# Quantised attention: scores in two pairs of banks and two single banks, singles left first, stacks turned behind them

### What does this kernel compute?

```python
q = _fq_sym(q * scale, axis=-1)         # integers times one scale for each row
k = _fq_sym(k, axis=-1)
v = _fq_sym(v, axis=2)
attn = softmax(einsum('bhqd,bhkd->bhqk', q, k), axis=-1)
attn = _fq_unsigned(attn, axis=-1)      # round(255 * attn / row maximum)
out = einsum('bhqk,bhkd->bhqd', attn, v)
return out @ Wp + bp
```

### Which lines change?

A block's four banks are now one pair (keys 0 to 1023), in banks 0 and 1 or 2 and 3 by turns, and two single banks, 4 and 5, which every block uses. ScalarE leaves the singles first, then the pair; TensorE refills each single as soon as its exponent is written. The pair of the next block is written while the present one is still in use. VectorE takes three maxima for a block instead of two, and the maxima of the singles come last, before the bias. A stack is turned directly behind the singles, ahead of the values; ScalarE copies it out before it waits for the bias, ahead of all three exponents, and a scale tile is taken before the next pair's maximum.

```diff
--- before.py
+++ after.py
@@ -203,10 +203,10 @@
         qa_rv = at("qa_rv", WA + 35.5625, [P, FT])
         qa_sm = at("qa_sm", WA + 35.625, [P, 2, HEADS])
         qa_nsq = at("qa_nsq", R + 16, [P, TT, HEADS])
-        qa_mx = at("qa_mx", R + 16.5, [P, 2, TT, 2])
+        qa_mx = at("qa_mx", R + 16.5, [P, 2, TT, 3])
         qa_m = at("qa_m", R + 16.75, [P, 2, TT])
         qa_nb = at("qa_nb", R + 17, [P, 2, TT])
-        qa_zp = at("qa_zp", R + 17.25, [P, 2, TT, 2])
+        qa_zp = at("qa_zp", R + 17.25, [P, 2, TT, 3])
         qa_z = at("qa_z", R + 17.5, [P, 2, TT])
         qa_rz = at("qa_rz", R + 17.75, [P, TT])
         qa_rzrep = at("qa_rzrep", WA + 36, [P, TT, 4, HD])
@@ -216,7 +216,9 @@
         qa_vl, qa_vl_out = sem("qa_vl"), sem("qa_vl_out")
         qa_v_q, qa_vt, qa_v_made = sem("qa_v_q"), sem("qa_vt"), sem("qa_v_made")
         qa_ints, qa_kt_made = sem("qa_ints"), sem("qa_kt_made")
-        qa_s, qa_max, qa_nb_made, qa_exp = sem("qa_s"), sem("qa_max"), sem("qa_nb_made"), sem("qa_exp")
+        qa_max, qa_nb_made = sem("qa_max"), sem("qa_nb_made")
+        qa_pair_in, qa_single_in = sem("qa_pair_in"), sem("qa_single_in")
+        qa_pair_out, qa_single_out = sem("qa_pair_out"), sem("qa_single_out")
         qa_turned, qa_taken = sem("qa_turned"), sem("qa_taken")
         qa_qrep_made, qa_rzrep_made = sem("qa_qrep_made"), sem("qa_rzrep_made")
         qa_rt_made, qa_pv, qa_oz, qa_rz_made = sem("qa_rt_made"), sem("qa_pv"), sem("qa_oz"), sem("qa_rz_made")
@@ -241,9 +243,11 @@
         qa_uses += [("z0", FT - 1), ("z1", FT - 1)]
         qa_no = {x: i + 1 for i, x in enumerate(qa_uses)}
 
-        def qa_pair(u):
-
-            return psum[:, u % 3 * 2:u % 3 * 2 + 2, :].rearrange("p a b -> p (a b)")
+        QS = 4
+
+        def qa_pair(n):
+
+            return psum[:, n % 2 * 2:n % 2 * 2 + 2, :].rearrange("p a b -> p (a b)")
 
 
 
@@ -594,7 +598,7 @@
                     pe.wait_ge(qa_taken, qa_no[use] - 1)
                 if what == "r":
                     words = qa_r[:, i % 3, :].bitcast(F32)
-                    pe.wait_ge(qa_exp, 2 * i + 2)
+                    pe.wait_ge(qa_pair_out, i + 1)
                     for j in range(4):
                         ins = nc.tensor.transpose(bank(6)[:, j * P:(j + 1) * P], words[:, j * P:(j + 1) * P],
                                                   ident[:, :])
@@ -619,19 +623,27 @@
                                                   ident[:, :])
                 ins.then_inc(qa_turned, 1)
 
-            def qa_scores(u):
-
-                n, c = u // 2, u % 2
+            def qa_score(n, b, k):
+
                 h, t = divmod(n, TT)
-                if t == 0 and c == 0:
-                    pe.wait_ge(qa_taken, qa_no["ka1", h])
-                if u >= 3:
-                    pe.wait_ge(qa_exp, u - 2)
+                return mm(bank(b), qa_qa[:, h % 2, t * P:(t + 1) * P], qa_ka[:, h % 2, k * 512:(k + 1) * 512],
+                          start=True, stop=True)
+
+            def qa_scores_pair(n):
+
+                if n % TT == 0:
+                    pe.wait_ge(qa_taken, qa_no["ka1", n // TT])
+                if n >= 2:
+                    pe.wait_ge(qa_pair_out, n - 1)
                 for j in range(2):
-                    k = (c * 2 + j) * 512
-                    ins = mm(bank(u % 3 * 2 + j), qa_qa[:, h % 2, t * P:(t + 1) * P], qa_ka[:, h % 2, k:k + 512],
-                             start=True, stop=True)
-                ins.then_inc(qa_s, 1)
+                    ins = qa_score(n, n % 2 * 2 + j, j)
+                ins.then_inc(qa_pair_in, 1)
+
+            def qa_scores_single(n, c):
+
+                if n >= 1:
+                    pe.wait_ge(qa_single_out, 2 * (n - 1) + c + 1)
+                qa_score(n, QS + c, 2 + c).then_inc(qa_single_in, 1)
 
             def qa_values(p, part):
 
@@ -648,16 +660,17 @@
 
             for use in qa_uses[:3]:
                 qa_turn(use)
-            qa_scores(0)
+            qa_scores_pair(0)
             for n in range(QT + LAG + 2):
                 if n < QT:
-                    qa_scores(2 * n + 1)
+                    for c in range(2):
+                        qa_scores_single(n, c)
+                if n <= QT and qa_extra(n):
+                    qa_turn(qa_extra(n))
                 if LAG <= n < QT + LAG:
                     qa_values((n - LAG) // 2, (n - LAG) % 2)
-                if n <= QT and qa_extra(n):
-                    qa_turn(qa_extra(n))
                 if n + 1 < QT:
-                    qa_scores(2 * n + 2)
+                    qa_scores_pair(n + 1)
                 if 1 <= n <= QT:
                     qa_turn(("r", n - 1))
             for use in qa_uses[-2:]:
@@ -1017,18 +1030,23 @@
 
             v.tensor_scalar(qa_nsq[:, :, :], qa_sq[:, :, :], -1.0, None, ALU.mult).then_inc(qa_ints, 1)
 
-            def qa_maximum(u):
-
-                n, c = u // 2, u % 2
+            def qa_max_pair(n):
+
                 h, t = divmod(n, TT)
-                dve.wait_ge(qa_s, u + 1)
-                v.tensor_reduce(qa_mx[:, h % 2, t, c:c + 1], qa_pair(u), AX_X, ALU.max).then_inc(qa_max, 1)
+                dve.wait_ge(qa_pair_in, n + 1)
+                v.tensor_reduce(qa_mx[:, h % 2, t, 0:1], qa_pair(n), AX_X, ALU.max).then_inc(qa_max, 1)
+
+            def qa_max_single(n, c):
+
+                h, t = divmod(n, TT)
+                dve.wait_ge(qa_single_in, 2 * n + c + 1)
+                v.tensor_reduce(qa_mx[:, h % 2, t, 1 + c:2 + c], bank(QS + c), AX_X, ALU.max).then_inc(qa_max, 1)
 
             def qa_bias(n):
 
                 h, t = divmod(n, TT)
                 mx = qa_mx[:, h % 2, t, :]
-                dve.wait_ge(qa_max, 2 * n + 2)
+                dve.wait_ge(qa_max, 3 * n + 3)
                 step(v.tensor_reduce(qa_m[:, h % 2, t:t + 1], mx, AX_X, ALU.max))
                 v.tensor_scalar(qa_nb[:, h % 2, t:t + 1], qa_m[:, h % 2, t:t + 1], qa_nsq[:, t, h:h + 1], LN255,
                                 ALU.mult, ALU.add).then_inc(qa_nb_made, 1)
@@ -1043,7 +1061,7 @@
 
             def qa_inverse(h):
 
-                dve.wait_ge(qa_exp, 2 * TT * (h + 1))
+                dve.wait_ge(qa_pair_out, TT * (h + 1))
                 step(v.tensor_reduce(qa_z[:, h % 2, :], qa_zp[:, h % 2, :, :], AX_X, ALU.add))
                 if h >= 1:
                     dve.wait_ge(qa_rzrep_made, h)
@@ -1057,15 +1075,16 @@
                                        bank(6), ALU.mult, ALU.mult).then_inc(qa_taken, 1)
 
             dve.wait_ge(qa_vt, KT)
-            qa_maximum(0)
+            qa_max_pair(0)
             for n in range(QT + 1):
                 if n < QT:
-                    qa_maximum(2 * n + 1)
+                    for c in range(2):
+                        qa_max_single(n, c)
                     qa_bias(n)
-                if n + 1 < QT:
-                    qa_maximum(2 * n + 2)
                 if qa_extra(n) and qa_extra(n)[0][0] == "z":
                     qa_take_z(qa_extra(n)[1], int(qa_extra(n)[0][1]))
+                if n + 1 < QT:
+                    qa_max_pair(n + 1)
                 if n >= 1:
                     qa_take_words(n - 1)
                 if n % TT == 2 and n > TT:
@@ -1370,14 +1389,12 @@
                     dst = qa_ka[:, h % 2, int(what[2]) * 1024:(int(what[2]) + 1) * 1024]
                 s.copy(dst, turn_bank[0:3 * HD, :]).then_inc(qa_taken, 1)
 
-            def qa_exponent(u):
-
-                n, c = u // 2, u % 2
+            def qa_exponent(n, scores, key, i):
+
                 h, t = divmod(n, TT)
-                act.wait_ge(qa_nb_made, n + 1)
-                s.activation(qa_r[:, n % 3, c * 1024:(c + 1) * 1024], qa_pair(u), ACT.Exp,
-                             bias=qa_nb[:, h % 2, t:t + 1], scale=qa_sq[:, t, h:h + 1],
-                             accum_out=qa_zp[:, h % 2, t, c:c + 1]).then_inc(qa_exp, 1)
+                return s.activation(qa_r[:, n % 3, key:key + scores.shape[1]], scores, ACT.Exp,
+                                    bias=qa_nb[:, h % 2, t:t + 1], scale=qa_sq[:, t, h:h + 1],
+                                    accum_out=qa_zp[:, h % 2, t, i:i + 1])
 
             def qa_take_out(hc):
 
@@ -1392,13 +1409,14 @@
             for use in qa_uses[:3]:
                 qa_take_stack(*use)
             for n in range(QT):
-                if n < QT:
-                    if n % 4 == 2 and n >= 10:
-                        qa_take_out((n - 10) // 4)
-                    qa_exponent(2 * n)
-                    if qa_extra(n) and qa_extra(n)[0][0] != "z":
-                        qa_take_stack(*qa_extra(n))
-                    qa_exponent(2 * n + 1)
+                if qa_extra(n) and qa_extra(n)[0][0] != "z":
+                    qa_take_stack(*qa_extra(n))
+                if n % 4 == 2 and n >= 10:
+                    qa_take_out((n - 10) // 4)
+                act.wait_ge(qa_nb_made, n + 1)
+                for c in range(2):
```

(2 more changed lines are left out.)

### What does the profiler show before the change?

How to read it: one execution, slowest core, us unless ns; L and a number is a source line. 1 busy time by engine, 2 the same in 40 slices (tenths; PEclk the granted TensorE clock), 3 DMA queues, 4 the chain that set the end, 5 groups by cost and what they waited for, 6 DMA issues and landing times.

```text
span 2216.0 us, 21763 instructions
## 1 busy us (share of the span) xinstructions
PE 1924.4 (87%) x7536; PEld 972.2 (44%) x7536; DVE 1261.7 (57%) x2542; ACT 918.8 (41%) x1681; POOL 406.1 (18%) x280
## 2 busy tenths in 40 slices
PE   7999999977767667677899987999989999979998
PEld 3466644333333334333444433333324333335885
DVE  1377665767777777777565373455442454432555
ACT  0177701036666666666211131344431444423552
POOL 1000010025565656564210010000000000003000
PEclk9999999977988999989999998999999999989999
DMA  7133300010000000000020101112110111310000
GB/s 271 29 74 82 103 19 0 0 77 0 1 1 1 1 1 1 1 1 1 22 84 0 62 5 43 30 35 68 35 43 0 32 43 33 136 38 0 1 1 38
DMA packets 23996, 78.39 MB, mean 35 GB/s; under 512 B 7504, under 2 KB 7632, under 8 KB 21072
## 3 DMA queue, kind: packets, MB, share of 16 engines
q1 hardware_dynamic: 23888, 77.01, 11.6%
HBM read 43.43 MB, written 2.10 MB: 21 GB/s over the span
## 4 chain that ended last, share of the span: by engine, by line
PE 66%; DVE 18%; ACT 8%; issue 4%; DMA 1%; SPq 1%; POOL 1%; POOLq 0%; DVEq 0%; ACTq 0%
PE psum L483 32%; PE psum L774 11%; DVE qa_mx L1025 5%; ACT qa_r L1378 5%; PE psum L766 4%; PE psum L632 4%; PE psum L540 3%; PE psum L748 3%; PE psum L645 3%; PE psum L520 2%; PE psum L599 2%; DVE qa_words L1041 2%; PE psum L529 2%; ACT qa_ka L1371 1%; DVE x_tok L902 1%
## 5 line engine op out<-in xcount | busy, mean ns | idle before, releaser
L1378 ACT ACTIVATE qa_r<-psum,qa_nb,qa_sq 128x1024 uint8<-128x1024 f32 x256 | 306.8, 1201 | 205.5 <-DVE qa_nb L1033 205.5
L1025 DVE TENSOR_REDUCE qa_mx<-psum 128x1 f32<-128x1024 f32 x256 | 311.8, 1218 | 71.9 <-PE psum L632 71.4
L1585 POOL CAST qa_rt<-qa_words 128x2048 bf16<-128x2048 uint8 x128 | 242.0, 1891 | 250.1 <-DVE qa_words L1041 188.6
L1180 DVE TENSOR_REDUCE ca_mx<-psum 128x1 f32<-128x512 f32 x256 | 173.1, 689 | 200.4 <-PE psum L748 200.4
L774 PE MATMUL psum<-ca_e,ca_v 128*64 128x512 f32 x512 | 260.8, 611 | 0.0
L1504 ACT ACTIVATE ca_e<-psum 128x512 f32<-128x512 f32 x256 | 149.4, 597 | 230.0 <-PE psum L766 228.4
L632 PE MATMUL psum<-qa_ka,qa_qa 96*128 96x512 bf16 x512 | 177.7, 435 | 65.4 <-ACT qa_r L1378 64.2
L599 PE MATMUL psum<-ident,qa_r 128*128 128x128 f32 x512 | 89.2, 302 | 111.9 <-ACT qa_ka L1371 71.3
L645 PE MATMUL psum<-qa_rt,qa_v 128*32 128x256 bf16 x1024 | 160.3, 309 | 0.9 <-POOL qa_rt L1585 0.9
L599 PEld LDWEIGHTS psum<-ident,qa_r 128*128 128x128 f32 x512 | 69.4, 158 | 161.7 <-ACT qa_ka L1371 86.9
L1627 POOL TENSOR_TENSOR me_wgl<-me_wg,me_wgh 128x2048 fp32r<-128x2048 f32 x2 | 9.0, 4506 | 715.6 <-ACT me_wgh L1526 715.6
(11 more groups left out here) (246 smaller groups left out, 3114.7 us busy)
## 6 DMA issues: line engine op xcount, KB each, us to landing
ca_ks<-ca_kp SPq DMA_DIRECT2D x96, 128.0 KB, 2.3
ca_qs<-ca_qp SPq DMA_DIRECT2D x96, 64.0 KB, 2.0
sa_qs<-sa_high SPq DMA_DIRECT2D x32, 128.0 KB, 2.3
sa_ks<-sa_high SPq DMA_DIRECT2D x32, 128.0 KB, 2.4
qa_ctx<-in_ctx SPq DMA_DIRECT2D x1, 4096.0 KB, 13.7
ca_ctx<-in_ctx SPq DMA_DIRECT2D x2, 2048.0 KB, 10.1
me_w<-in_me_w SPq DMA_DIRECT2D x2, 2048.0 KB, 8.9
x_feat<-in_x_feat SPq DMA_DIRECT2D x2, 1024.0 KB, 8.0
```

Source lines behind the costliest of these rows:

```text
L1025: v.tensor_reduce(qa_mx[:, h % 2, t, c:c + 1], qa_pair(u), AX_X, ALU.max).then_inc(qa_max, 1)
L1180: v.tensor_reduce(ca_mx[:, i // 2, i % 2:i % 2 + 1], bank(n % 2), AX_X, ALU.max).then_inc(ca_max, 1)
L1378: s.activation(qa_r[:, n % 3, c * 1024:(c + 1) * 1024], qa_pair(u), ACT.Exp, bias=qa_nb[:, h % 2, t:t + 1], scale=qa_sq[:, t, h:h + 1], ac ...
L1585: g.tensor_copy(qa_rt[:, p % 3, :, n % 2 * P:(n % 2 + 1) * P].rearrange("p (b j) q -> p b j q", b=4), qa_words[:, n % 3, :].bitcast(U8).re ...
```

### How fast was the old version?

| what | value |
|---|---|
| time, median of 3 (lowest to highest) | 2222.88 us (2221.13 to 2223.55) |
| the profiled execution's own time | 2217.79 us |
| its span | 2216.0 us |
| busy over the span: PE, DVE, ACT, POOL | 87%, 57%, 41%, 18% |
| from 560 to 1000 us: blocks of the attention | 97 |
| the same stretch: mean of the reduction of two maxima to one (L1032) | 155 ns |
| from 800 to 840 us: PE, DVE, ACT, POOL busy | 28.24, 29.69, 25.75, 23.28 us |
| the same 40 us: mean granted TensorE clock, share of full | 0.90 |
| from 680 to 720 us, and from 640 to 680 us: the same clock | 0.91, 0.83 |

### Faster or slower?

The edit saved 4.6% of the run time.

The kernel after the change takes 2119.41 us (median of 4, 2118.4 to 2121.8), against 2222.01 us for the kernel before in the same comparison: a ratio of 0.954, 95% interval 0.9524 to 0.9557. The forecast was 2135 us, with a range of 2100 to 2172 us.

A forecast was written before the change was run, and what follows sets the result against it. The prediction took a loop between engines to bound the attention stage at 4.54 us a block. VectorE's 3.65 us plus 0.2 us gives 3.85 us, saving 0.69 us x 128 = 88 us of 2222.88: 2135 us, range 2100 to 2172.

The forecast's parts named there:

- the stack blocks: Attention stage: blocks with a stack take 5.24 us, held by a copy between exponents; the change would fit it into ScalarE's wait.
- that the new banks would help: Attention stage: refilling singles early and writing the next pair a block ahead would shorten exponent-to-bias to about 3.0 us.
- a second loop: Attention stage: the way from exponent to score, maximum and bias would drop to about 3.0 us and stop setting the pace.
- that VectorE alone would set the pace: Attention stage after the change: VectorE's work would set the time of a block, about 3.65 us.
- The term for the third maximum: VectorE in each attention block: two maxima of 0.689 us replace one of 1.218 us, costing 0.16 us a block.
- the term for waits and the rest: Attention blocks: 0.2 us added for VectorE's waits for the pair's scores in stack blocks, scale tiles and inverse of sums.
- the clock: TensorE in the attention stage: shorter idle stretches should leave fewer half-speed matmuls; no separate size, counted within the range.
- The rival: Attention stage: in-order TensorE meets more waits, VectorE waits for every pair; 4.6 us a block, 2231 us; chance of slower 0.04.

### Why was the prediction right, and which of its steps were not?

**The main cause.** The old order made ScalarE copy an operand stack between two exponents, and the turn of the words, which shares bank 6, waited for that copy. In a stack block (one that turns a stack) the way bias, exponent (1.20 us), copy (0.99 us), word turn, word copy, maximum, bias took 5.24 us, against 3.69 us in a plain block. In the kernel before, between the bias at 804.22 us and the one at 809.46 us:

```profile
804.47 1.20 ACT L1378 ACTIVATE qa_r<-psum,qa_nb,qa_sq 128x1024 uint8<-128x1024 f32 x1 [1.87 <-DVE qa_nb L1033]
...
805.67 0.99 ACT L1371 COPY qa_ka<-psum 96x1024 bf16<-96x1024 bf16 x1
...
806.72 0.66 PE L599 MATMUL psum<-ident,qa_r 128*128 128x128 f32 x4 [2.54 <-ACT qa_ka L1371]
...
807.41 0.69 DVE L1041 TENSOR_SCALAR qa_words<-psum 128x512 uint32<-128x512 uint32 x1 [1.84 <-PE psum L599]
...
808.02 1.21 DVE L1025 TENSOR_REDUCE qa_mx<-psum 128x1 f32<-128x1024 f32 x1
```

With only the stacks moved (and the scale tiles taken earlier), on the old three pairs of banks, the kernel took 2115.54 us, ratio 0.9537 (0.9514 to 0.9559) to the kernel before; the full change took 2119.41 us, ratio 0.954. With only the banks changed it took 2234.53 to 2246.21 us, ratio 1.0089. The move of the stacks is the whole gain.

**Which part of that move.** All on the old banks and with the scale tiles taken early: with ScalarE's copy ahead of both exponents but the stack still turned behind the values the kernel took 2150.46 us, with the stack turned early but the copy still between the exponents 2205.95 us, with both moved 2115.54 us. The copy must stand where ScalarE idles, and its input must be there by then. With both moved the traced stage is 98.8 us shorter: 69.7 us lie in the 45 stack blocks, 21.6 us in the blocks behind them, 8.7 us in the six blocks with a scale tile, and the others are 1.2 us longer.

**Right: the stack blocks.** The prediction named the copy between two exponents and TensorE's 89.9 us of idle time ahead of the word turns as the cost. That wait fell to 0.4 us, and the stack blocks went from 5.24 us to between 3.9 and 4.2 us. Of the 89.9 us, 77.9 us ended with a stack's copy; the other 12.0 us ended with a scale tile.

**Wrong: that the new banks would help.** The prediction counted the loop from exponent to score, maximum and bias as a second loop that had to be broken, and took the plain blocks from 3.69 us down with it. That way did get shorter: an estimate is 3.22 us, the 3.36 us of an unheld block less the 0.14 us between the end of the second single's refill (805.84) and the start of its maximum (805.98); the prediction had about 3.0 us. In the last head, where nothing is turned beside the words, plain blocks did go from 3.69 us to 3.64 and 3.48 us by turns, 3.56 us on the mean. But the same new layout lengthens stack blocks, which take 3.69 us on the old banks and 3.9 to 4.2 us on the new. Over the stage these cancel: 477.2 us with the old banks, 478.1 us with the new. So the step that failed is that breaking this loop would shorten the stage.

**Wrong: that VectorE alone would set the pace, with 3.65 us.** The sum of its durations overstates its work, since an operation that needs nothing from the one ahead starts before that one has ended. A block of the kernel after in which it never waited took 3.36 us:

```profile
803.52 0.21 DVE L1051 TENSOR_SCALAR qa_nb<-qa_m,qa_nsq 128x1 f32<-128x1 f32 x1
803.65 1.21 DVE L1037 TENSOR_REDUCE qa_mx<-psum 128x1 f32<-128x1024 f32 x1
804.78 0.68 DVE L1059 TENSOR_SCALAR qa_words<-psum 128x512 uint32<-128x512 uint32 x1
805.38 1.28 DVE L1043 TENSOR_REDUCE qa_mx<-psum 128x1 f32<-128x512 f32 x2
806.69 0.16 DVE L1050 TENSOR_REDUCE qa_m<-qa_mx 128x1 f32<-128x3 f32 x1
806.88 0.21 DVE L1051 TENSOR_SCALAR qa_nb<-qa_m,qa_nsq 128x1 f32<-128x1 f32 x1
```

The term for the third maximum, 0.16 us, was too high for the same reason: from start to start a maximum over 512 columns takes 0.60 us and one over 1024 takes 1.13 us, so the step costs 0.07 us. What was mis-sized the other way is the term for waits and the rest, 0.20 us, against 0.40 us measured (3.76 - 3.36). VectorE waited 0.26 us a block for the pair's scores, and longer waits in the first head and the work for the scale tiles and sums come on top. In the kernel after, where VectorE waits, the way that holds it is bias, exponents of the two singles, refill of the second, values, next pair's scores, its maximum. Behind the bias at 803.52 us the second single's exponent ends at 805.31, its refill starts at 805.45, the stack turn at 805.68, the values at 806.22 and the pair's scores at 807.20; VectorE waits until 807.84. In the next block, which turns nothing beside the words, the refill starts at 809.06, the values at 809.38 and the pair's scores at 810.36, and VectorE does not wait for them. The two errors nearly cancel, so the nearness of the forecast is in part luck: 3.85 us a block forecast, 3.76 us measured, and 0.09 us x 127 is 11 of the 16 us by which the forecast lay too high.

**Half seen: the clock.** The prediction left matmuls at half speed to the range. They were a good part of the gain, and its sum held them unnoticed, since the 4.54 us a block that it started from is the mean over all blocks, slow ones included. In the kernel before TensorE idled for 2.0 to 3.0 us ahead of the word turn in stack blocks, the granted clock from 500 to 960 us was 0.88, and the block behind a stack block averaged 4.15 us against 3.69 us at full clock (heads 4 to 14); three such blocks in each of 15 heads make 0.46 x 45 = 21 us, beside 1.55 x 45 = 70 us for the stack blocks themselves. The values of a block took 1.05 us at 2.4 GHz and 1.89 us at 1.2 GHz. Where the idle stretches are gone the clock is 0.99, both with the full change and with the stacks alone, and in the latter the block behind a stack block takes 3.69 us from the second head on. With only the copy moved, which leaves the stack blocks at 4.45 us but no idle stretch of TensorE over 1.14 us, the clock is 0.99 too and the blocks behind take 3.69 us from the second head on; with only the turn moved, where TensorE still idles for 1.6 to 2.0 us, it is 0.91, and they range from 3.69 to 4.8 us. The Trainium skill, "TensorE: Matmul & The Clock Gate", section "A second HAM failure mode: psum-queue depth-cycling", describes a kernel whose TensorE idles briefly between groups of matmuls as it cycles through PSUM banks, so that its clock swings between the two levels and throughput is lost to it. This case's traces agree, with 0.88 against 0.99. Idle stretches are not all that counts, however: with the pair's scores put ahead of the values in TensorE's order (2117.56 us) the clock fell in four blocks, though no idle stretch from 500 to 960 us was longer than 0.83 us. What made it fall there stays open.

**The rival.** A TensorE that meets more waits in its order, at 4.6 us a block and 2231 us, did not come about. VectorE did wait for the pair, but in 50 of 107 blocks and at most 0.75 us at a time (560 to 960 us), and from the second head on no block took more than 4.21 us. With the pair's exponent written first, ahead of the singles' (2259.17 us), no block of the stage took less than 4.46 us, and there VectorE waited for the singles' scores too.

### What carries over to other kernels?

A small service task (here a 1 us copy that frees a shared bank) belongs in the time in which its engine waits for something else, and its producer must be early enough to meet it there; moving only one of the two kept 16 or 71 of about 103 us, and some 9 us of either came from the scale tiles. When a change bundles a new buffer layout with a new order, try the order alone: here it was the whole gain and needed none of the layout. A pace worked out from one engine's durations needs the start-to-start distances of a stretch in which it never waits.

### What did the runs show of the hardware that was not expected?

- An exponent over 512 columns with a sum takes ScalarE 0.76 us from start to start on the mean of the kernel after, and one over 1024 columns 1.20 us in the kernel before (804.47 to 805.67), so that two halves cost 0.32 us more than one whole. Two rows of the kernel after:

```profile
804.54 0.77 ACT L1395 ACTIVATE qa_r<-psum,qa_nb,qa_sq 128x512 uint8<-128x512 f32 x1
...
805.29 1.20 ACT L1395 ACTIVATE qa_r<-psum,qa_nb,qa_sq 128x1024 uint8<-128x1024 f32 x1
```

  The Trainium skill, "ScalarE: Activation LUTs", section "What ACT_TABLE_LOAD costs", gives 186 ns plus 0.833 ns a column and about 93 ns for each operand that points to one value a partition; with two of them (bias and scale) that is an estimate of 0.80 us and 1.22 us. The durations measured here, 0.77 and 1.20 us, agree within 0.03 us.
- On VectorE a maximum over 512 columns takes 679 ns and one over 1024 takes 1220 ns, so halving costs 138 ns by the durations. But an operation that waits for nothing and needs no result of the one ahead starts some 0.08 us before the recorded end (a pair's maximum at 803.65 us lasts 1.21 us, the word copy starts at 804.78 us), which is why a sum of durations is too long; from start to start, halving costs 0.07 us.
